# Two images' planes side by side, products on 64x64 quarters of TensorE, and a gather of the moved channels alone

### Which function is being tuned?

```python
def _spiral_offsets(c_in, a_max, t):          # c_in 64, a_max 3, t 8
    for c in range(c_in):
        if 0 <= c < c_in / 2:
            ac = math.floor(2 * a_max / c_in * c)
        else:
            ac = math.floor(2 * a_max - 2 * a_max / c_in * c)
        angle = c * 2 * math.pi / t
        dh, dw = round(ac * math.cos(angle)), round(ac * math.sin(angle))
        offs.append((dh, dw))

def _L0_conv_ref(x, weight, bias, offsets):
    x_padded = jnp.pad(x, ((0, 0), (0, 0), (P, P), (P, P)))
    h_idx = (P + offsets[:, 0])[:, None] + jnp.arange(h)[None, :]
    w_idx = (P + offsets[:, 1])[:, None] + jnp.arange(w)[None, :]
    sampled = x_padded[:, c_idx[:, None, None], h_idx[:, :, None], w_idx[:, None, :]]
    return jnp.einsum('bchw,co->bohw', sampled, weight) + bias[None, :, None, None]

def _L1_conv_ref(x, weights):
    return jnp.einsum('oc,bchw->bohw', _expand_weights(weights), x)

def _gn(v, G=32, eps=1e-5):                   # two channels to a group, over the whole plane
    ...
    return ((g - m) / jnp.sqrt(s + eps)).reshape(v.shape)

x = x + _L0_conv_ref(_gn(x), L0_conv_weight, L0_conv_bias, L0_conv_offsets)
x = x + _L1_conv_ref(_gn(x), L1_conv_weights)   # x is float32, 64 x 64 x 112 x 112
```

### Which lines change?

Two images now share the partitions: an image's 64 channels lie whole on partitions 0 to 63, its neighbour's on 64 to 127, 12544 elements each, so that a core works on 4 pairs in place of 8 images, in chunks of 1792 columns. Products are made of 64x64 quarters. Layer 0 of a piece takes four: two of `pairs` itself, with a weight that is the identity plus the rows of the channels with offset zero, and two of `shifted`, with the other rows, added in the same PSUM bank. `shifted` holds the two images swapped, so its two products use the other two quarters; they are issued behind the next group's products of `pairs` or layer 1. The gather gives a channel with offset zero an index past the end, which is left out; `shifted` is filled with zeros once. VectorE's evacuation of layer 0 no longer reads the image, since the product holds it. There are three buffers for pairs, and one for `shifted` in seven chunks.

```diff
-IMAGE_BUFS = 5
-SHIFT_BUFS = 2
+CHUNK_GROUPS = 2
+CHUNK = CHUNK_GROUPS * GROUP
+CHUNKS = PLANE // CHUNK
+PAIR_BUFS = 3
...
+LOW, HIGH = slice(0, C), slice(C, P)
+LAYER1_AFTER = [(0,) * 14, (1,) * 11 + (0,) * 3, (0,) * 3 + (1,) * 11, (1,) * 14]
+LAYER1_BETWEEN = 3
+STATS_AFTER = [(0, 0, 0, 0, 2, 2, 0, 0, 2, 2, 0, 0, 2, 2), (2, 2, 2, 2, 2, 2, 2, 2, 3, 3, 3, 3, 0, 0),
+               (2, 2, 2, 2, 2, 2, 2, 2, 3, 3, 3, 3, 0, 0), (0,) * 14]
+GATHER_AFTER = 4
+SKIPPED = float(1 << 25)
...
 # sync: loads of the first three pairs, then store and load chunk by chunk
+            for n in range(PAIR_BUFS, PAIRS):
+                for j in range(CHUNKS):
+                    store(n - PAIR_BUFS, j)
+                    load(n, j)
...
 # gpsimd
+            for j in range(CHUNKS):
+                nc.gpsimd.memset(shifted[j][:], 0.0).then_inc(shifted_cleared, 1)
...
+            for n in range(PAIRS):
                 pool.wait_ge(index_ready, n + 1)
+                pool.wait_ge(x_loaded[n % PAIR_BUFS][GATHER_AFTER], 16 * pair_uses(n))
+                for j in range(CHUNKS):
+                    if n > 0:
+                        pool.wait_ge(l0_filled, (n - 1) * GROUPS + (j + 1) * CHUNK_GROUPS)
                     nc.gpsimd.indirect_dma_start(
-                        shift_buf(n)[:, chunk_span(j)], None, x_elements,
-                        bass.IndirectOffsetOnAxis(ap=index[:, n, first:first + 1], axis=0)) \
-                        .then_inc(gathered[n % SHIFT_BUFS][j], 16)
+                        shifted[j][:], None, x_elements,
+                        bass.IndirectOffsetOnAxis(ap=index[:, n, j:j + 1], axis=0),
+                        bounds_check=SHARE + 2 * HALO - 1, oob_is_err=False).then_inc(gathered[j], 16)
...
 # vector
+            then(V.tensor_scalar(unmoved[:], flat_shift[:], 0.0, None, ALU.is_equal))
+            then(V.scalar_tensor_tensor(gather_shift[:], unmoved[:], SKIPPED, flat_shift[:], ALU.mult, ALU.add))
+            then(V.tensor_tensor(gather_shift[:], gather_shift[:], to_other[:], ALU.add))
...
+            then(V.tensor_scalar(w0_unmoved[:], w0_rows, unmoved[:], None, ALU.mult))
+            then(V.tensor_tensor(w0_moved[:], w0_rows, w0_unmoved[:], ALU.subtract))
...
             def layer0(n, g):
                 t = n * GROUPS + g
                 dve.wait_ge(l0_filled, t + 1)
-                V.scalar_tensor_tensor(group(image(n), g), products_in(slot_of(0, t)), bias0[:, n % 2, :],
-                                       group(image(n), g), ALU.add, ALU.add,
-                                       accum_out=x1_sums[:, n % 2, 0, g:g + 1]).then_inc(l0_added, 1)
+                V.tensor_scalar(pieces_of(pair(n), g), products_in(slot_of(0, t)), minus_bias0[:, n % 2, :], None,
+                                ALU.subtract, ALU.add, accum_out=x1_sums[:, n % 2, 0, g:g + 1]).then_inc(l0_added, 1)
...
 # tensor
-            def products(weight, source, g, slot):
-                from_, into = group(source, g), products_in(slot)
-                for k in range(GROUP_PIECES):
-                    ins = nc.tensor.matmul(into[:, k, :], weight, from_[:, k, :], start=True, stop=True)
-                return ins
+            def from_shifted(t, k):
+                n, g = divmod(t, GROUPS)
+                if k == 0:
+                    if g % CHUNK_GROUPS == 0:
+                        pe.wait_ge(edges_fixed, n * CHUNKS + g // CHUNK_GROUPS + 1)
+                    pe.wait_ge(x_summed, t + 1)
+                into, weight = products_in(slot_of(0, t))[:, k, :], w0_swapped[:, n % 2, :]
+                piece = shifted_pieces(g)[:, k, :]
+                nc.tensor.matmul(into[HIGH, :], weight[LOW, :], piece[LOW, :], start=False, stop=True)
+                ins = nc.tensor.matmul(into[LOW, :], weight[HIGH, :], piece[HIGH, :], start=False, stop=True)
+                if k == GROUP_PIECES - 1:
+                    ins.then_inc(l0_filled, 1)
...
             def layer0(n, g):
...
+                weight = w0_plain[:, n % 2, :]
+                for k in range(GROUP_PIECES):
+                    into, piece = products_in(slot_of(0, t))[:, k, :], pieces_of(pair(n), g)[:, k, :]
+                    nc.tensor.matmul(into[LOW, :], weight[LOW, :], piece[LOW, :], start=True, stop=False)
+                    ins = nc.tensor.matmul(into[HIGH, :], weight[HIGH, :], piece[HIGH, :], start=True, stop=False)
+                    if k == GROUP_PIECES - 1:
+                        ins.then_inc(x_summed, 1)
+                    if waiting is not None:
+                        from_shifted(waiting, k)
+                waiting = t
...
             def layer1(t):
...
+                for k in range(GROUP_PIECES):
+                    into, piece = products_in(slot_of(1, t))[:, k, :], pieces_of(pair(n), g)[:, k, :]
+                    nc.tensor.matmul(into[LOW, :], weight[LOW, :], piece[LOW, :], start=True, stop=True)
+                    ins = nc.tensor.matmul(into[HIGH, :], weight[HIGH, :], piece[HIGH, :], start=True, stop=True)
+                    if k == GROUP_PIECES - 1:
+                        ins.then_inc(l1_filled, 1)
+                    if waiting is not None:
+                        from_shifted(waiting, k)
+                waiting = None
```

More of the change, by code:

```diff
@@ L71 @@
 PARAMETERS = BIAS + 1
[L74 to L81, removed]
+SWAPPED_MEAN, GROUP_BIAS, SWAPPED_STATS = 3, 4, 8
 def build(nc, x, offsets, parameters, out):
@@ L157, in build, with pair, pair_uses, chunk_span @@
         bias_in = column(BIAS)
[L159 to L169, removed]
+        def pair(n):
+            return pairs[n % PAIR_BUFS]
+        def pair_uses(n):
+            return n // PAIR_BUFS + 1
+        def chunk_span(j):
+            return slice(j * CHUNK, (j + 1) * CHUNK)
+        def pieces_of(t, g):
             return t[:, g * GROUP:(g + 1) * GROUP].rearrange("p (b c) -> p b c", b=GROUP_PIECES)
+        def shifted_pieces(g):
+            return pieces_of(shifted[g // CHUNK_GROUPS], g % CHUNK_GROUPS)
         def products_in(slot):
@@ L177, in build @@
         chains = [("x", 0), ("x1", 0), ("x", 1)]
-        for n in range(2, IMAGES):
+        for n in range(2, PAIRS):
             chains += [("x", n), ("x1", n - 1)]
-        chains.append(("x1", IMAGES - 1))
+        chains.append(("x1", PAIRS - 1))
         def x_chain(n):
@@ L186, in x1_chain @@
             return chains.index(("x1", n))
-        TOTAL = IMAGES * GROUPS
+        TOTAL = PAIRS * GROUPS
         following = {}
         order, done = [], 0
-        for n in range(IMAGES):
+        for n in range(PAIRS):
             for g in range(GROUPS):
@@ L213, in _ @@
         def _(sp):
-            def load(n):
-                for j in range(CHUNKS):
[L216 to L227, removed]
@@ L230, in _ @@
[L230 to L242, removed]
@@ L243, in _, with load @@
-            for n in range(IMAGES - IMAGE_BUFS, IMAGES):
-                store(n)
-            for b in range(IMAGE_BUFS):
-                for j in range(CHUNKS):
-                    sp.wait_ge(stored[b][j], 16 * len(range(b, IMAGES, IMAGE_BUFS)))
+            def load(n, j):
+                if n >= PAIR_BUFS:
+                    sp.wait_ge(stored[n % PAIR_BUFS][j], 16 * pair_uses(n - PAIR_BUFS))
+                elif n == PAIR_BUFS - 1 and j == 0:
+                    sp.wait_ge(w1_placed, 1)
+                sp.dma_start(pair(n)[:, chunk_span(j)], x_pairs[n, :, chunk_span(j)]) \
+                    .then_inc(x_loaded[n % PAIR_BUFS][j], 16)
@@ new lines, in store @@
+            def store(n, j):
+                sp.wait_ge(l1_evacuated, n * GROUPS + (j + 1) * CHUNK_GROUPS)
+                sp.dma_start(out_pairs[n, :, chunk_span(j)], pair(n)[:, chunk_span(j)]) \
+                    .then_inc(stored[n % PAIR_BUFS][j], 16)
+            for rows in (LOW, HIGH):
+                sp.dma_start(offs[rows, :], channel_offsets).then_inc(offsets_loaded, 16)
+            for rows in (LOW, HIGH):
+                sp.dma_start(params[rows, :], channel_parameters).then_inc(params_loaded, 16)
@@ new lines, in _ @@
+            for n in range(PAIR_BUFS):
+                for j in range(CHUNKS):
+                    load(n, j)
+            for n in range(PAIR_BUFS, PAIRS):
+                for j in range(CHUNKS):
+                    store(n - PAIR_BUFS, j)
+                    load(n, j)
+            for n in range(PAIRS - PAIR_BUFS, PAIRS):
+                for j in range(CHUNKS):
+                    store(n, j)
+            for b in range(PAIR_BUFS):
+                for j in range(CHUNKS):
+                    sp.wait_ge(stored[b][j], 16 * len(range(b, PAIRS, PAIR_BUFS)))
@@ L260, in _ @@
-            for n in range(IMAGES):
+                nc.gpsimd.tensor_scalar(w1_diagonals[:, j, :], identity[:], column(W1_ROW + j), 1.0,
+                                        ALU.mult, ALU.mult).then_inc(w1_spread, 1)
+            pool.wait_ge(shifted_cleared, CHUNKS)
+            for n in range(PAIRS):
                 pool.wait_ge(index_ready, n + 1)
```

(88 more changed lines are left out.)

359 lines of the change are left out of this document (179 added, 180 removed).

### What did one profiled run look like?

How to read it: one execution, slowest core, us unless ns; L and a number is a source line. 1 busy time by engine, 2 the same in 40 slices (tenths; PEclk the granted TensorE clock), 3 DMA queues, 4 the chain that set the end, 5 groups by cost and what they waited for, 6 DMA issues and landing times.

```text
span 242.3 us, 2019 instructions; the slowest of 8 cores (240.0 to 242.3 us)
## 1 busy us (share of the span) xinstructions
PE 195.3 (81%) x530; PEld 97.9 (40%) x530; DVE 170.9 (71%) x483; ACT 121.3 (50%) x187; POOL 35.6 (15%) x45
## 2 busy tenths in 40 slices
PE   0512993488799999999999993799967999999940
PEld 0512441333444554454455441344423544555510
DVE  4477299859998999899799961959739988723000
ACT  2020155033575776575675660556607765686640
POOL 2930060060033014000320000500023000000000
PEclk9985599689999999999999999689999999999996
DMA  6999999999999999999999999999999999999994
GB/s 100 302 331 333 328 334 342 310 344 304 321 331 331 308 340 367 330 327 289 302 339 308 322 333 290 336 320 319 289 311 314 346 408 344 347 350 352 348 360 178
DMA packets 13611, 77.45 MB, mean 320 GB/s; under 512 B 1696, under 2 KB 1824, under 8 KB 13600
## 3 DMA queue, kind: packets, MB, share of 16 engines
q1 hardware_dynamic: 9504, 51.63, 63.4%
q0 software_dynamic: 4096, 25.69, 34.1%
HBM read 51.63 MB, written 25.69 MB: 319 GB/s over the span
## 4 chain that ended last, share of the span: by engine, by line
PE 44%; DMA 32%; DVE 16%; SPq 2%; ACT 1%; issue 1%; DVEq 0%
PE slot L534 42%; DMA out<-images 19%; DMA images<-in_x 12%; DVE images L459 6%; DVE bn L376 5%; PE mean_ps L578 1%; DVE shifted L451 1%; PE stats_ps L565 1%; ACT images L292 1%; DVE shifted L447 1%; SPq L219 1%; PE stats_ps L571 1%; SPq L226 1%; ACT square_out L282 0%; DVE moments L380 0%
## 5 line engine op out<-in xcount | busy, mean ns | idle before, releaser
L534 PE MATMUL slot<-shifted,w_scaled 128*128 128x448 f32 x224 | 97.1, 567 | 9.4 <-DVE images L459 6.5
L534 PE MATMUL slot<-images,w_scaled 128*128 128x448 f32 x224 | 94.5, 562 | 0.0
L459 DVE SCALAR_TENSOR_TENSOR images<-slot,bias,images 128x896 f32<-128x896 f32 x56 | 64.0, 1143 | 21.6 <-PE slot L534 21.4
L292 ACT ACTIVATE images<-slot,bias 128x896 f32<-128x896 f32 x56 | 56.2, 1006 | 36.3 <-PE slot L534 30.2
L376 DVE BATCH_NORM_STATS2 bn<-images 128x6 f32<-128x448 f32 x112 | 62.3, 612 | 15.0 <-DMA images<-in_x 15.0
L282 ACT ACTIVATE square_out<-images,shift_guess 128x896 f32<-128x896 f32 x56 | 57.9, 1034 | 27.2 <-DVE images L459 27.2
L534 PEld LDWEIGHTS slot<-shifted,w_scaled 128*128 128x128 f32 x224 | 41.7, 196 | 47.2 <-issue 33.5
L534 PEld LDWEIGHTS slot<-images,w_scaled 128*128 128x128 f32 x224 | 43.6, 198 | 39.9 <-issue 39.7
L269 POOL DMA_INDIRECT shifted<-in_x,index x32 | 30.5, 955 | 144.6 <-issue 73.1
L297 ACT ACTIVATE small<-small 128x1 f32<-128x1 f32 x16 | 3.2, 203 | 37.3 <-DVE small L409 19.9
L578 PE MATMUL mean_ps<-x_stats_g,w_scaled 128*128 128x1 f32 x32 | 6.0, 256 | 8.1 <-DVE w_scaled L424 5.1
(11 more groups left out here) (42 smaller groups left out, 58.3 us busy)
## 6 DMA issues: line engine op xcount, KB each, us to landing
images<-in_x SPq DMA_DIRECT2D x24, 896.0 KB, 12.8
out<-images SPq DMA_DIRECT2D x24, 896.0 KB, 14.7
images<-in_x SPq DMA_DIRECT2D x8, 448.0 KB, 15.4
out<-images SPq DMA_DIRECT2D x8, 448.0 KB, 15.8
shifted<-in_x,index POOLq DMA_INDIRECT x32, 13.2
params<-in_parameters SPq DMA_DIRECT2D x1, 239.0 KB, 3.4
offs<-in_offsets SPq DMA_DIRECT2D x1, 1.0 KB, 1.8
```

Of the source, the lines that this page charges most:

```text
L292: nc.scalar.activation(group(image(n), g), products_in(slot_of(1, t)), ACT.Identity, bias=bias1[:, n % 2, :]).then_inc(l1_evacuated, 1)
L459: V.scalar_tensor_tensor(group(image(n), g), products_in(slot_of(0, t)), bias0[:, n % 2, :], group(image(n), g), ALU.add, ALU.add, accum_o ...
L534: ins = nc.tensor.matmul(into[:, k, :], weight, from_[:, k, :], start=True, stop=True)
```

### What were the times without the change?

| | |
|---|---|
| time, median of 3 runs (lowest to highest) | 251.25 us (249.77 to 252.57) |
| span of the profiled execution, slowest core | 242.3 us |
| span of the other cores | 240.0 to 242.2 us |
| granted TensorE clock, mean of the cores | 0.915 to 0.963 of full speed |
| busy: TensorE, VectorE, ScalarE, GpSimd | 195.3, 170.9, 121.3, 35.6 us |
| chain that ended last | PE 44%, DMA 32%, DVE 16% |

### What was expected?

The prediction took TensorE's products and DMA as nearly equal bounds: 30 + 170 + about 8 + 8 + 5 make 221 us, against DMA's 216; with 9 us between span and time, it forecast 230 us, range 216 to 288.

### Did it help?

Run time went up by 12.1%.

The changed kernel takes 281.45 us (median of 4 runs, 280.05 to 281.63), the kernel before 250.8 us beside it: a ratio of 1.1208, 95% interval 1.1155 to 1.1262. It is slower by 31 us, where 230 us were forecast. The spans of its cores are 275.4 to 278.9 us, against 240.0 to 242.3 us, so the slowest core's grew by 36.6 us. The granted clock is not the difference: the means of the cores are 0.942 to 0.956, against 0.915 to 0.963. The times of the experiments are those of executions in which no half of the chip was granted a lower clock; where only one or two such stand, no interval is given.

The account below looks back on a forecast made before the run.

Parts of the forecast that it names:

- The DMA term: DMA traffic of the whole kernel: gather shrinks from 25.69 to 17.3 MB, so at most 26 us come off the span.
- TensorE's mechanism: Slot products on TensorE: four quarters of the array work side by side, so 672 smaller products again take 170 us.
- the lower clock: TensorE's products: about 8 us added to their 170 us because the clock is lower at times.
- Its rival: TensorE's products: only two quarters overlap, 255 us of products, about 290 us in all; slower by over 1% had 0.35.
- the sum of waits: TensorE's path: 30 us start, 170 products, about 8 clock, 8 chains between pairs, 5 last store make 221 us.
- 8 in chains between pairs: Change from pair to pair: chains of small steps add 8 us to TensorE's path.
- The 9 us added for what lies between span and time: Outside the span: the 9 us between span and time before were added again to reach the forecast time.
- The late start: Start of the kernel: statistics wait for 6.4 MB instead of 3.2, so first products begin near 30 us instead of 24.

### Why was the prediction wrong?

**Outcome and main cause.** The kernel became slower by 31 us because TensorE, with about the same amount of work, stands idle for 74.8 us instead of 37.8 us. It starts later (32.6 us of this lie ahead of its first slot product, 18.6 us before), it waits for the gather in layer 0 of the first pair, and between the layers and the pairs it waits for VectorE's statistics and the chains behind them, with too little other work that is ready. Experiments undid somewhat under half of the loss: with the second pair's load held behind the first pair's gather and the stores of the first pair issued two ahead, the kernel took 270.5 us, and with layer 1 spread over the change of pairs also, 265.6 us, where the changed kernel took 281.45 us and the kernel before 245.9 to 246.1 us beside these runs. The rest is read from the trace.

**The DMA term was right in its bytes and did not count.** The prediction took up to 26 us off the span, since the gather fell from 25.69 to 17.27 MB and the DMA engines had been full from end to end. The bytes fell so. But the engines are full only while the first three pairs come in; from 90 to 150 us their share is 0.68, where it was 1.00. When the bound that was read off the profile goes, another takes its place at once. With all channels gathered the kernel took 287.2 us: the smaller gather is worth about 6 us by these times.

**TensorE's mechanism was right, its size too small.** The prediction took 170 us if the four quarters work side by side, and 8 us for the lower clock. They do work so: four 64x64 instructions start within 20 ns, and four more 0.37 us later. But TensorE was busy for 195.4 us from its first slot product on, 17.4 us more than these 178 us. The page before could have told this: 195.3 us busy there, for the same 170 us by the prediction's count. Its rival, that only two quarters overlap because a product's second instruction needs the same quarter as its first, named 290 us. That number is near to what was measured by chance: the mechanism is not there, and with the prediction's own other terms its 255 us would have made 315 (30 + 255 + 8 + 8 + 5 + 9). That the measured 281 us lie inside the range of 216 to 288 us, which reached up to this rival, is chance too.

**The step that failed is the sum of waits**: "30 + 170 + about 8 at the lower clock, 8 in chains between pairs and 5 for the last store make 221 us". The span was 278.9 us. The first product came at 35.6 us, and 5.6 us passed from the last slot product to the end, near enough. But TensorE's idle time behind the first product is 42.2 us (74.8 - 32.6), not 8; this is 34.2 of the 57.9 us by which the span was missed. The trace of the kernel before has 19.2 us there already. Of the 42.2 us, 13.8 lie in layer 0 of the first pair: the loads of three pairs are issued at once, the gather that is needed first shares the engines with them, and its chunks land every 5.7 us where TensorE would take 3.0 us for each. The larger part lies behind it, above all 8.8 us between the two layers of the first pair and 11.2 us at the change from the second pair to the third, in waits for VectorE. The 9 us added for what lies between span and time were too many: in the traced execution after they are 2.7 us (281.63 - 278.9).

**The late start weighs little by itself.** The prediction added 6 us for statistics that wait for 6.4 MB instead of 3.2. In the kernel before, a first product 13 us later cost about 1 us; in the changed kernel with the three edits named above, one 10 us earlier (from statistics of half a plane) gained about 1 us, which is within the scatter. In the second case layer 0 of the first pair ended only 1 us earlier: the second pair's loads and statistics lie between its groups.

**A floor behind a floor.** With the second pair's load held back alone, 13.6 us had been won by 89 us, but on the slowest core all but about 2 us of them were gone by 200 us: the fourth pair's load follows a chain of store, wait, load and next store, its last chunk landed at 187 us, and VectorE stood 9.8 us for it. That run took 278.3 us, the one with the stores ahead alone 280.3 us, and the one with both 270.5 us.

**What stays open.** With the three edits 19.7 us are left (265.6 - 245.9). By 90 us that run's TensorE had been busy for 41.6 us (4.29 + 29.38 + 7.95 in its stretches) against 61.1 us in the kernel before, about the same difference, so most of the loss lies there. From 72 to 90 us its VectorE was busy 15.88 of 18 us, with the second pair's statistics and the chain to its weights, while TensorE had 7.95 us of work. That a unit of two images needs twice the loads and statistics before the next layer's work is ready is the likely reason; it was argued and not tried. Nor were the parts of the change tried one at a time: no run has the smaller gather, or the quarters, with one image in the partitions as before.

### What carries over to other kernels?

Fewer bytes on a saturated DMA are worth only what the next bound leaves: before counting them, ask what the compute engine would wait for if transfers were free, above all at the start and where one unit of work follows another. A larger unit of work makes each of these changes longer. A trace of the kernel before also tells how long its compute engine waits in all; a forecast of less needs a reason. When two delays stand in a row, undoing either alone shows little; look in the trace for where the won time is lost again, and on which cores.

### What was not expected of the hardware?

The time of a gather did not follow its rows while loads ran beside it: with 86 of 128 rows its chunks came every 5.7 us, with all 128 every 5.5 us ((70.08 - 42.71) / 5). In the second case a chunk of the gather and one of a load, 0.92 MB each, make 5.5 us at the 331 GB/s of that stretch of the changed kernel. The Trainium skill, DMA: Bandwidth & Descriptors, Queues, rings and completion order, says that a DMA engine takes turns between its queues packet by packet; the second number agrees with it. One thing more can be read from the packets of the two runs, first with 86 rows, then with all:

```profile
DMA packets 12433, 69.13 MB, mean 248 GB/s; under 512 B 2712, under 2 KB 2840, under 8 KB 12416
...
DMA packets 12433, 77.55 MB, mean 268 GB/s; under 512 B 1536, under 2 KB 1664, under 8 KB 12416
```

A row that is left out still takes a packet, a small one: the number of packets is the same, and 1176 more are under 512 bytes, 42 rows in each of 28 gathers. Whether this is why leaving rows out did not help was not tried.

A conversion of 128x2 elements on VectorE took 3.78 us in the changed kernel while GpSimd cleared `shifted`, and 0.17 us before; it was not on the path.
